# Weight gathers of an expert-routed layer issued half by half, and W2 staged as f32 like W1

**Profiler page.** How to read it: one execution, slowest core, us unless ns; L and a number is a source line. 1 busy time by engine, 2 the same in 40 slices (tenths; PEclk the granted TensorE clock), 3 DMA queues, 4 the chain that set the end, 5 groups by cost and what they waited for, 6 DMA issues and landing times.

```text
span 1488.8 us, 31294 instructions; the slowest of 8 cores (1405.3 to 1488.8 us)
## 1 busy us (share of the span) xinstructions
PE 1199.2 (81%) x10099; PEld 665.3 (45%) x10099; DVE 674.5 (45%) x1546; ACT 613.2 (41%) x1877; POOL 398.5 (27%) x399
## 2 busy tenths in 40 slices
PE   3898999889989999617888788978889888888820
PEld 1333333222323222315666565655666566666610
DVE  4664766775535645653443333332333223322238
ACT  1345556756787787712222122212222122222237
POOL 2000001111111001044443434344433433433300
PEclk9999999999999998959998999999999989999965
DMA  9938767786699948129867567485665865828267
GB/s 202 162 47 128 142 138 142 144 141 110 116 143 146 174 91 191 67 89 274 234 157 184 152 185 200 143 227 159 184 198 126 245 171 145 239 44 263 31 178 300
DMA packets 119816, 238.62 MB, mean 160 GB/s; under 512 B 30384, under 2 KB 33840, under 8 KB 118448
## 3 DMA queue, kind: packets, MB, share of 16 engines
q0 software_dynamic: 55216, 78.29, 35.3%
q1 hardware_dynamic: 64448, 158.34, 32.4%
HBM read 785.70 MB, written 82.58 MB: 583 GB/s over the span
## 4 chain that ended last, share of the span: by engine, by line
PE 59%; DMA 17%; issue 11%; DVE 6%; DVEq 4%; ACT 2%; POOL 1%; ACTq 0%; SPq 0%; POOLq 0%
PE pb L848 22%; PE pb L656 7%; DMA W1a<-w,idx 7%; PE pb L858 6%; DMA W1b<-w,idx 6%; PE pb L712 5%; PE pb L739 5%; PE pb L665 4%; PE pb L675 3%; PE pb L744 3%; DMA WV<-wv 2%; DVEq L1014 2%; PE pb L818 1%; ACT slab L904 1%; DVEq L1233 1%
## 5 line engine op out<-in xcount | busy, mean ns | idle before, releaser
L995 ACT ACTIVATE hT<-pb,b1p 128x128 bf16<-128x128 f32 x624 | 177.7, 369 | 561.9 <-PE pb L848 503.5
L904 ACT ACTIVATE slab<-pb 128x512 bf16<-128x512 f32 (+3 forms) x896 | 316.2, 477 | 187.7 <-PE pb L712 185.4
L858 PE MATMUL pb<-W2b,hT 128*128 128x512 bf16 x640 | 141.4, 379 | 0.0
L858 PE MATMUL pb<-W2a,hT 128*128 128x512 bf16 x640 | 141.4, 379 | 0.0
L739 PE MATMUL pb<-slab,VS 128*64 128x512 bf16 (+3 forms) x640 | 125.7, 380 | 17.7 <-DVE slab L1185 15.7
L529 POOL DMA_DIRECT2D w2b<-w x56 | 31.8, 568 | 369.7 <-PE pb L712 363.8
L848 PE MATMUL pb<-zTb,W1b 128*128 128x128 bf16 x1536 | 108.4, 234 | 26.7 <-issue 17.3
L848 PE MATMUL pb<-zTa,W1a 128*128 128x128 bf16 x1536 | 102.3, 230 | 29.2 <-DMA W1a<-w,idx 19.2
L744 PE MATMUL pb<-slab,FS 128*64 128x512 bf16 (+3 forms) x640 | 118.6, 360 | 0.0
L848 PEld LDWEIGHTS pb<-zTb,W1b 128*128 128x128 bf16 x1536 | 99.5, 106 | 37.2 <-issue 35.7
L848 PEld LDWEIGHTS pb<-zTa,W1a 128*128 128x128 bf16 x1536 | 96.5, 104 | 36.3 <-issue 35.1
(11 more groups left out here) (275 smaller groups left out, 1726.8 us busy)
## 6 DMA issues: line engine op xcount, KB each, us to landing
wst<-w SPq DMA_DIRECT2D x56, 1024.0 KB
w2b<-w POOLq DMA_DIRECT2D x56, 512.0 KB
W2b<-w2b SPq DMA_DIRECT2D x16, 1024.0 KB
W2a<-w2b SPq DMA_DIRECT2D x12, 1024.0 KB
x1f<-x1d SPq DMA_DIRECT2D x4, 2048.0 KB, 27.2
accf<-accd SPq DMA_DIRECT2D x8, 1024.0 KB, 15.0
y<-accf SPq DMA_DIRECT2D x16, 512.0 KB, 4.2
xt<-x SPq DMA_DIRECT2D x15, 512.0 KB, 8.0
```

The source lines that it names most:

```text
L858: r = e.matmul(PB[2 * (u % 2) + hs][:, :], hT[u % 2][:, fc * 128:(fc + 1) * 128], W2s[h][:, fc * 1024 + hs * 512:fc * 1024 + hs * 512 + 51 ...
L904: r = e.activation(slab[it % 4][:, hp * 512 + a0:hp * 512 + a1], PB[2 * (it % 2) + hp][:, a0:a1], AF.Exp, bias=float(bias), scale=0.125)
L995: e.activation(hT[u % 2][:, fc * 128:(fc + 1) * 128], PB[bk][:, c0:c0 + 128], AF.Gelu, bias=b1[:, n:n + 1], scale=1.0).then_inc(s_ge, 1)
```

**Timings so far.**

- median of 3 runs: 1483.58 us (1481.25 to 1494.88)
- profiled execution, own time: 1490.33 us
- its span, slowest core (core 7): 1488.8 us
- spans of all cores: 1405.3 us (core 3) to 1488.8 us
- PE / DVE / ACT / POOL busy: 81% / 45% / 41% / 27% of the span
- mean granted TensorE clock, core 7 / core 3: 0.917 / 0.929
- chain that ended last: PE 59%, DMA 17%, issue 11%, DVE 6%

**Task.**

```python
x = L0_attn_x                                   # 8 x 2048 x 1024, f32
x = x + layernorm(attn(layernorm(x)))           # 16 heads, causal, ALiBi-like bias, out @ Wo
# second half, the mixture of experts (E = 8, two experts for each token):
z = layernorm(layernorm(x))                     # inner one with ln_g, ln_b
probs = softmax(z @ rW + rb); topv, topi = top_k(probs, 2); w = topv / sum(topv)
hid = gelu(einsum('bth,ehf->btef', z, W1) + b1)         # W1: 8 x 1024 x 2048, f32
outs = einsum('btef,efh->bteh', hid, W2) + b2           # W2: 8 x 2048 x 1024, f32
mixed = sum(outs * w)                           # over the chosen experts
x = x + layernorm(z_in + mixed)                 # z_in: the layer's input
```

**Patch.** The DRAM copy of W2 in bf16 goes, and with it the 56 casting DMAs that GpSimd issued during attention. The staging loads through `wst` now carry 16 pieces of 1 MB a run instead of 8: W1 first, then W2, both f32; VectorE casts all 16 (three or four in each unit). The gathers before slots 1 to 4 are as many and as large as before, but each of the two halves of a matrix has its own wait, and its own semaphore toward TensorE: half 0 of W1 for unit u+1 is issued when half of unit u's W1 matmuls are done, half 1 when all are; for W2 in the same way. GpSimd's order in a unit changes with it; the scatter of unit u-1 now stands behind both W1 gathers of unit u+1. TensorE waited for a whole matrix before its first matmul; now it waits for half 0 there and for half 1 at the ninth block.

```diff
--- before.py
+++ after.py
@@ -24,7 +24,7 @@
 NU = NRUN * CAP
 TABR = E * 2048 + 128
 SPARE = 256
-NPC = 8
+NPC = 16
 GB = (4, 5, 7)
 KB = 1024
 
@@ -183,7 +183,6 @@
     accd = dscr("accd", [T + SPARE, C], F32)
     zd = dscr("zd", [T + SPARE, C], BF16)
     tab = dscr("tab", [TABR, 16], F32)
-    w2b = dscr("w2b", [(E - 1) * 256, 8192], BF16)
 
     pl = Plan()
     U = pl.unit
@@ -332,8 +331,7 @@
         s_w0 = [sem("s_w0_%d" % q) for q in range(4)]
         s_ws = [sem("s_ws%d" % k) for k in range(3)]
         s_cv = sem("s_cv")
-        s_cw, s_w2l = sem("s_cw"), [sem("s_w2l0"), sem("s_w2l1")]
-        s_wg = [[sem("s_wg%d_%d" % (h, q)) for q in range(2)] for h in range(2)]
+        s_wg = [[sem("s_wg%d_%d" % (h, q)) for q in range(4)] for h in range(2)]
         s_l = [sem("s_l%d" % k) for k in range(4)]
         s_b1a, s_b1 = sem("s_b1a"), sem("s_b1")
         s_li = sem("s_li")
@@ -444,17 +442,10 @@
                     n = NPC * (r - 1) + k
                     if n >= 3:
                         e.wait_ge(s_cv, n - 2)
-                    e.dma_start(out=wst[n % 3][:, :], in_=rows_of(w1_in, r)[:, k * 2048:k * 2048 + 2048],
+                    src = w1_in if k < 8 else w2_in
+                    e.dma_start(out=wst[n % 3][:, :],
+                                in_=rows_of(src, r)[:, k % 8 * 2048:k % 8 * 2048 + 2048],
                                 max_dma_last_dim=2048).then_inc(s_ws[n % 3], 16)
-                    if k % 2:
-                        if k == 1 and r == 1:
-                            e.wait_ge(s_cw, 16 * 56)
-                        if k == 1 and r >= 2:
-                            e.wait_ge(s_m2, 16 * CAP * (r - 1))
-                        j = k // 2
-                        e.dma_start(out=W2s[r % 2][:, j * 4096:(j + 1) * 4096],
-                                    in_=rows_of(w2b, r - 1)[:, j * 4096:(j + 1) * 4096],
-                                    max_dma_last_dim=2048).then_inc(s_w2l[r % 2], 16)
                 if r >= 2:
                     e.wait_ge(s_y, CAP * (r - 1))
                     e.dma_start(out=b2s[r % 2][:, :], in_=bass.AP(tensor=b2_in.tensor, offset=r * C,
@@ -506,7 +497,6 @@
 
             it_c3 = GRP[24][2]
 
-            ncast = 0
             for it in range(NIT + 6):
 
                 if it == it_c3 + 4:
@@ -523,12 +513,6 @@
                     first_w1(1)
                     first_w1(3)
                     first_w2(3)
-                if it >= 16 and it % 4 == 0 and ncast < 56:
-                    e.wait_ge(s_sc, 2 * it + 1)
-                    r0 = 32 * ncast
-                    e.dma_start(out=w2b[r0:r0 + 32, :], in_=w2_in[256 + r0:288 + r0, :], max_dma_last_dim=4096
-                                ).then_inc(s_cw, 16)
-                    ncast += 1
                 if it == 10:
                     e.wait_ge(s_fu, N[("X", 4)] + 1)
                     e.dma_start(out=WO[:, :], in_=wo_in.rearrange("p cc d -> p (cc d)")).then_inc(s_wo, 16)
@@ -573,23 +557,19 @@
                                      in_offset=bass.IndirectOffsetOnAxis(idx[:, 3 * NU + u:3 * NU + u + 1], 0),
                                      bounds_check=last_b2, oob_is_err=False).then_inc(s_b2g[h], 16)
 
-            def w1_gather(u):
-                h = u // CAP % 2
-                e.wait_ge(s_h, 16 * u)
-                for q in range(2):
-                    col = (1 + q) * NU + u
-                    e.indirect_dma_start(out=W1s[h][:, q * 8192:(q + 1) * 8192], out_offset=None, in_=w1_in,
-                                         in_offset=bass.IndirectOffsetOnAxis(idx[:, col:col + 1], 0),
-                                         bounds_check=last_w, oob_is_err=False).then_inc(s_wg[h][0], 16)
-
-            def w2_gather(u):
-                h = u // CAP % 2
-                e.wait_ge(s_m2, 16 * u)
-                for q in range(2):
-                    col = (1 + q) * NU + u
-                    e.indirect_dma_start(out=W2s[h][:, q * 8192:(q + 1) * 8192], out_offset=None, in_=w2_in,
-                                         in_offset=bass.IndirectOffsetOnAxis(idx[:, col:col + 1], 0),
-                                         bounds_check=last_w, oob_is_err=False).then_inc(s_wg[h][1], 16)
+            def w1_gather(u, q):
+                h, col = u // CAP % 2, (1 + q) * NU + u
+                e.wait_ge(s_h, 16 * (u - 1) + 8 * (q + 1))
+                e.indirect_dma_start(out=W1s[h][:, q * 8192:(q + 1) * 8192], out_offset=None, in_=w1_in,
+                                     in_offset=bass.IndirectOffsetOnAxis(idx[:, col:col + 1], 0),
+                                     bounds_check=last_w, oob_is_err=False).then_inc(s_wg[h][q], 16)
+
+            def w2_gather(u, q):
+                h, col = u // CAP % 2, (1 + q) * NU + u
+                e.wait_ge(s_m2, 16 * (u - 1) + 8 * (q + 1))
+                e.indirect_dma_start(out=W2s[h][:, q * 8192:(q + 1) * 8192], out_offset=None, in_=w2_in,
+                                     in_offset=bass.IndirectOffsetOnAxis(idx[:, col:col + 1], 0),
+                                     bounds_check=last_w, oob_is_err=False).then_inc(s_wg[h][2 + q], 16)
 
             def y_scatter(u):
                 e.wait_ge(s_y, u + 1)
@@ -612,20 +592,25 @@
                 list_gather(u)
             z_gather(3)
             for u in range(NU):
+                same = (u + 1) % CAP != 0
                 if u % CAP:
-                    w2_gather(u)
+                    w2_gather(u, 1)
                 if u + 6 < NU:
                     list_gather(u + 6)
+                if same:
+                    w1_gather(u + 1, 0)
+                if u % CAP:
+                    b2_gather(u)
+                if same:
+                    w1_gather(u + 1, 1)
                 if u == 1:
                     u_stored(e)
                 if u >= 1:
                     y_scatter(u - 1)
-                if u % CAP:
-                    b2_gather(u)
-                if (u + 1) % CAP:
-                    w1_gather(u + 1)
                 if u + 4 < NU:
                     z_gather(u + 4)
+                if same:
+                    w2_gather(u + 1, 0)
             y_scatter(NU - 1)
             e.wait_ge(s_ad, 16 * NU)
 
@@ -821,11 +806,9 @@
             def loaded(u, w, q):
                 r, i = u // CAP, u % CAP
                 if i:
-                    e.wait_ge(s_wg[r % 2][w], 32 * ((CAP - 1) * (r // 2) + i))
-                elif r and w == 0:
-                    e.wait_ge(s_cv, NPC * (r - 1) + 4 * (q + 1))
+                    e.wait_ge(s_wg[r % 2][2 * w + q], 16 * ((CAP - 1) * (r // 2) + i))
                 elif r:
-                    e.wait_ge(s_w2l[r % 2], 64 * ((r + 1) // 2))
+                    e.wait_ge(s_cv, NPC * (r - 1) + 8 * w + 4 * (q + 1))
                 else:
                     e.wait_ge(s_w0[2 * w + q], 32)
 
@@ -1408,8 +1391,9 @@
                     if k == 0 and run >= 2:
                         e.wait_ge(s_m2, 16 * CAP * (run - 1))
                     n = NPC * (run - 1) + k
+                    dst = W1s[run % 2] if k < 8 else W2s[run % 2]
                     e.wait_ge(s_ws[n % 3], 16 * (n // 3 + 1))
-                    e.tensor_copy(W1s[run % 2][:, k * 2048:k * 2048 + 2048], wst[n % 3][:, :]).then_inc(s_cv, 1)
+                    e.tensor_copy(dst[:, k % 8 * 2048:k % 8 * 2048 + 2048], wst[n % 3][:, :]).then_inc(s_cv, 1)
 
             def biases(k):
                 e.tensor_tensor(ap(b1t, 0, [[128, 4], [8, 16], [1, 8]]), ap(oneh, 32 * k, [[8, 4], [0, 16], [1, 8]]),
```

**Effect.** Faster: a run takes 6.6% less time than it did.

The changed kernel takes 1388.35 us (median; 1386.51 to 1388.92 us in three of the four executions) against 1482.65 us before: a ratio of 0.9336, 95% interval 0.9279 to 0.9393, or 94 us less. The forecast was 1447 us with a range down to 1415 us. The direction was right; the gain was two and a half times the 37 us that were forecast, and the time fell outside the range.

What follows compares the result with a forecast made beforehand. TensorE was taken to bound the expert layer, idling at a serial W1 gather hand-over. From 1483.6 us: 45 less for waits, 10 more for fuller DMA queues, 2 less for attention's casts, giving 1447 us, range 1415 to 1492.

Steps and rivals of the forecast that it cites:

- the serial hand-over over the W1 gather: Expert layer: W1 gather issued only after the previous unit's last W1 matmul; TensorE waits 51.3 us on the slowest core.
- a flight of 8 us against 7 us of W2 matmuls: Last W1 gather, issued at 1066.38, landed about 8 us later; W2 matmuls cover about 7 us; TensorE idled 3.25 us.
- the waits removed: Expert layer, slowest core: with the halves apart, about 45 of 51 us of TensorE's W1 gather waits go away.
- another term: Fuller DMA queues: late staging pieces or longer gather flights give back 10 us of the gain.
- the issue gaps stay: TensorE on the slowest core: all 40.8 us of issue gaps were taken to remain.
- the loss from the fuller DMA queues: Staging adds 4.2 MB of hardware-queue traffic per run, 13 us of DMA time; 10 us of the gain returns.
- The saturation that was named as the way to a slower kernel: DMA engines above 0.9, late casts, VectorE holding back zT and W2 pieces: about 1510 us; slower by over 1%, chance 0.15.
- seven runs of 8 us: In the slower case each of seven runs takes about 8 us longer beyond the gain, for about 1510 us.
- Too small: attention: Attention: removing the DRAM casts, on no wait of TensorE, saves 0 to 5 us; 2 us in the sum.

**Why the prediction was right in direction and too small.**

**The cause.** In the kernel before, ahead of most of the 32 units that may take another expert's weights, TensorE stood still until a gather, issued only when the unit before had ended its W1 matmuls, had landed. Issuing the gathers by halves, and needing the second half four microseconds later, took most of that away. With the halves alone, and W2's path as before, the kernel took 1366.3 to 1381.1 us where the kernel before took 1474.3 and 1486.1 us on the same chip: the whole gain and some more. With the W2 staging alone it took 1489.1 to 1500.6 us: no gain. With the halves issued early but TensorE waiting for both it took 1432.7 and 1437.2 us, so both ends of the split count.

**Right: where the time lay.** The prediction named the serial hand-over over the W1 gather as the place where TensorE idled. Its waits for gathers fell from 77.4 to 33.4 us a core in the change, and to 16.8 us with the halves alone. One reading was loose: it set a flight of 8 us against 7 us of W2 matmuls, which leaves 1 us, where the row had 3.25 us of idling. The other 2.3 us lie ahead of the flight, as GpSimd issued the second of the two gathers only that long after the last W1 matmul.

**Mis-sized: the waits removed.** The prediction summed the waits of the slowest core from 780 us on, had 51.3 us, and took 45 us of them away. The stage begins at 667 us; over all of it the same core waited 70.9 us, and the mean of the cores was 77.4 us. The halves alone removed 60.6 us of the mean, 16 us more than the term. The 44 us that the whole change removed look close to the 45 us by luck only: they are net of the new waits for W2 gathers, for which the prediction had another term.

**Left out: what a wait costs beyond its length.** This is the step that failed most. The prediction priced a wait at its idle time and had no term for the matmuls behind it. Of the kernel before, core 7, a group of W1 matmuls behind a longer wait and one behind a shorter; then the busy times, granted clock, DMA share and GB/s of the two stretches:

```profile
902.27 3.55 PE L848 MATMUL pb<-zTa,W1a 128*128 128x128 bf16 x32 [3.42 <-DMA W1a<-w,idx]
...
920.65 1.95 PE L848 MATMUL pb<-zTb,W1a 128*128 128x128 bf16 x32 [2.11 <-DMA W1a<-w,idx]
...
902.27:905.60 3.33, 3.33 (x32) 3.33 (x33) 0.00 (x0) 0.00 (x0) 2.77 (x3) 0.50 0.51 160
920.65:922.40 1.75, 1.75 (x32) 1.75 (x33) 0.55 (x1) 0.00 (x0) 1.48 (x2) 1.00 0.18 57
```

After 3.42 us of idling the 32 matmuls took 3.55 us, 111 ns each; after 2.11 us they took 1.95 us, 61 ns each (the flight of the last one included). The first group ran at a granted clock of 0.50, the lower of TensorE's two levels (1.2 instead of 2.4 GHz), the second at 1.00. The length of a wait alone does not decide it: with the staging alone changed, 32 such matmuls took 1.95 us behind a wait of 2.74 us, and before, behind one of 2.64 us, 3.15 us. The Trainium skill, "TensorE: Matmul & The Clock Gate", section "Wait — 56ns, not 53.3ns?", has matmuls of 128 columns start 106.7 ns apart at the lower level and 55.6 ns at the upper; the trace agrees (106 to 107 ns apart in the first group). Time at the lower clock fell from 74.9 to 29.1 us a core, and matmul busy time by 24.8 us, about half of those 45.8 us, with the same matmuls. From the slowest core before to the slowest after, busy time fell by some 40 us; half of the 55 us less at the lower clock, 28 us, is an estimate of the clock's part, and the rest stays open. With filler matmuls in front of the waits and everything else as before, the mean granted clock rose from 0.924 to 0.938, while the kernel's time stayed (ratio 0.9986, 0.9951 to 1.0021). So the clock follows the idling, and a filler that is longer than the wait gives back what it saves.

**Wrong: the issue gaps stay.** Issue gaps are idle time of TensorE for which the profile shows no cause, and the prediction kept all 40.8 us of them. The slowest core before had 42.4 us of them over the stage, and the slowest after has 16.8; in the mean of the cores they fell from 16.1 to 8.0 us, and with no weight gathers at all to 2.4 us. But with every gather there and TensorE waiting for both halves they were 2.2 us too, so the gathers alone do not make them. They are uneven: before, 23.7 to 42.4 us on cores 4 to 7 and under 1 us on cores 0 to 3; after, 7.5 to 27.1 us on cores 0 to 3 and under 1 us on the others. What makes the gaps, and what chooses the die, no run shows. The metric fell by more than the mean because the slowest core stood 38.5 us above the mean of the cores, and now stands 17.7 us above it. That the gaps are the reason is likely and not shown: in the two kernels with only 2.4 and 2.2 us of gaps the slowest core stood 9.8 and 13.5 us above the mean.

**Right in kind, too small: the loss from the fuller DMA queues.** 10 us were taken. The stage takes 643.8 us with the staging of W2 (644.7 us on the other chip, with the casts put back) and 620.9 us with the halves alone, so the loss is 23 us: 17 us more of gather waits, the rest other waits and clock. The saturation that was named as the way to a slower kernel was real in its first half (DMA share 0.89 to 0.94 on all cores), but pieces that came late held up VectorE and seldom TensorE: waits for zT, the tokens that VectorE prepares, came to a few us a core. The prediction's price for that way does not add up either: seven runs of 8 us on top of 1447 us give 1503 us and not 1510.

**Too small: attention.** 0 to 5 us were taken for the 56 casting DMAs. They cost some 8 to 11 us: the changed kernel starts the stage at 660.9 us, and at 669.2 us with the casts put back; over all kernels the starts are 658.4 to 660.9 us without the casts and 667.8 to 670.2 us with them. By what way, no run shows; the prediction went by the fact that TensorE waits for none of these DMAs.

**The sum again**, for the mean core: -44 gather waits, -25 matmul busy time, about half of the 46 us less at the lower clock, -8 issue gaps, +5.5 other waits, -9 attention: -81 us, and -20.8 us for the slowest core coming nearer to the mean: -101 us in the profiled executions, -94 us in the medians. The forecast was -45 for waits, +10 for the fuller queues and -2 for attention, with nothing for the clock, the gaps or the distance of the slowest core.

**What to carry to other kernels.**

Price a repeated TensorE wait with what follows it: compare the same group of matmuls behind a long and a short wait, and add what the lower clock costs to the idle time. When a transfer must wait for a buffer, split both ends, so that one half is issued before the reader has finished the buffer and the other is needed only after the reader has begun on the first; with the gathers whole the stage took 729.6 us, with the issue alone split 694.4 us, with both 643.8 us. And read a change part by part: here the halves gave 94 us of the stage by themselves and W2's staging took 23 us of it back for 9 us in attention. The first part alone was the better kernel: 1366.3 to 1381.1 us, against 1386.5 to 1388.9 us for both on a different chip.

**What the hardware showed that was not expected.**

- A gather whose rows are all out of bounds is not free. Each sent 144 packets under 512 bytes and moved nearly no data. In the kernel after, the W1 gathers of core 7 landed 7.8 us after their issue at the median, 10.3 us at most, with the staging loads and others under way, and the last four, while the DMA engines moved 27 GB/s in all, 2.1 us after it. The Trainium skill, "DMA: Bandwidth & Descriptors", section "Anatomy of one DMA — SWDGE (gpsimd) path", puts the fixed part of such a DMA at about 2.0 us. The trace agrees for the last four; the rest of the 7.8 us comes with the other traffic.
- Taking the gathers away whole makes the kernel 10% faster (ratio 0.8983) although they carry nothing: 77.4 us of waits, 38 us of busy time (with 67 us less at the lower clock), and 14 us of issue gaps a core.
- Casting DMAs from DRAM to DRAM, issued by an engine that had time and waited for by nobody, delayed attention by some 8 to 11 us.
